# Cross-attention on eight cores: the mask enters the score banks by ScalarE and VectorE copies instead of TensorE products, and the second token tile is projected last

## The chip, the cores and the metric

The kernel runs on all eight NeuronCores of one Trainium2 chip. Each core works on 256 of the 2048 query tokens, and nothing is exchanged between cores. The metric is the device time of the slowest core in microseconds, the median of three runs. Engines are TensorE (PE, with its weight loads as PEld), VectorE (DVE), ScalarE (ACT), GpSimd (POOL) and SyncE (SP), which issues every DMA here.

## The reference

The inputs are x (4, 512, 512), a context (4, 64, 512), an additive mask (4, 1, 512, 64), and the weights and biases of one cross-attention layer with 32 query heads, 8 key/value heads and head size 16, all float32.

```
q = x @ Wq + bq;  k = ctx @ Wk + bk;  v = ctx @ Wv + bv      # k, v: 8 heads of 16
scores = einsum(q, k) / 4 + mask        # 32 heads, 4 share one k head; mask the same for all heads
attn = softmax(scores, axis=-1)         # over the 64 context tokens
out  = einsum(attn, v) @ Wo + bo + x
y    = (out - mean) * rsqrt(var + 1e-6) * gamma + beta       # over 512 columns
```

## The kernel before, in words

A core holds its 256 tokens (T) as two tiles of 128 (NT) and the 32 query heads as four chunks c of 8 heads (NC). For a chunk the scores are computed transposed: the partition is (key head, context token) and the column is the token. A chunk fills two PSUM banks, q = 0 and 1, of 128 partitions by 512 columns. A bank holds four key heads and 32 context tokens on its partitions; its two halves of 256 columns are the two halves of the 64 context tokens. Chunks 0 and 2 use the banks `ps_s[:, 0, q]`, chunks 1 and 3 the banks `ps_s[:, 1, q]`.

Each engine runs a program written out by hand, in order, with semaphores between the engines. TensorE's list (lines 333 to 375) is what orders the work: the projection of the queries (`queries`, L242), the mask (`place_mask`, L257), the scores (`scores`, L265), the subtraction of each row's maximum (`shift`, L277), the weighted values (`outputs`, L297), the transposes (`turn_outputs`, L310) and the output projection (`project`, L318 to L320, where both operands are split into a high and a low part and three products are summed). The chunks are interleaved, so that the maximum of a chunk (VectorE: `peaks` L455, `max_parts` L471 to L477) and its exponentials (ScalarE: `exps` L388) run while TensorE works on another chunk.

The mask is put into a score bank by two products per bank. `mask_pick` is a 0/1 matrix that picks the right context row for each partition; `mask_parts` is the mask split into a high and a low part (ScalarE L422, then VectorE L526). The mask arrives as 256 extra columns of the transfer `first_b`, with each row of its 64 context tokens stored twice. The first product of a bank opens it, with start=True, and the scores are then added.

SyncE issues eleven loads in a row at the start (L186 to L197): `head` (context, Wk and small constants), `first_a` and `first_b` (x transposed with the first chunk of Wq, half of the rows of x each), the next chunk of Wq, Wv, two more chunks of Wq, Wo in two parts, the bias/gamma/beta vectors, and x. Every one of them has 128 rows on both sides.

At the end `project(c, t)` adds chunk c to the output bank of tile t. VectorE then normalises each tile: `measure` (L557, L559), `centre` (L563) and `finish` (L571), with a power on GpSimd between (L611, L613). Before the change tile 1 has its chunk 0 projected early (`project(0, 1)`), ahead of `outputs(3)` of tile 0.

## Time and profile before

| | us |
|---|---|
| median of three runs | 47.47 |
| lowest, highest | 46.74, 48.42 |
| the profiled execution, device time | 47.47 |
| its span, slowest core (7) | 45.6 |
| spans of the eight cores | 44.3 to 45.6 |
| busy: PE, PEld, DVE, ACT, POOL | 34.8, 23.7, 20.7, 14.2, 9.9 |

The profile is of one execution, whose device time is 47.47 us, the same as the median; its span, from the first to the last instruction of the slowest core, is 45.6 us, and the other 1.9 us lie around it. The engines' busy times overlap, so they don't add up to the span. The view to start from is the chain of waits, which goes back from the last instruction to what released it and so names the work that set the end. The timeline tells how long each instruction took and how long its engine had been idle before it.

### The profile page before, as it was taken

What the parts mean: (1) busy time and instruction counts of PE and PEld (TensorE: products, weight loads), DVE (VectorE), ACT (ScalarE), POOL (GpSimd) and SP (SyncE); (2) the same over time, 40 slices, a digit from 0 to 9 for tenths busy, and PEclk for the clock granted to TensorE, in tenths of its full rate; (3) what the DMA queues carried; (4) which work ended last, traced back from release to release, by engine and by line L of the source; (5) the groups of instructions that cost most, each with busy time, mean ns of one, the idle gap of its engine ahead of it and who ended that gap; (6) DMA issues with size and microseconds to landing.
All of it is one profiled execution on the core that took longest, in us unless ns stands there. A gap on an engine that the chain in (4) does not pass through costs nothing.

```text
span 45.6 us, 739 instructions; the slowest of 8 cores (44.3 to 45.6 us)
## 1 busy us (share of the span) xinstructions
PE 34.8 (76%) x276; PEld 23.7 (52%) x276; DVE 20.7 (45%) x52; ACT 14.2 (31%) x30; POOL 9.9 (22%) x20
## 2 busy tenths in 40 slices
PE   2999862729999999999999999999989199600000
PEld 1321822327669946868678885596676188100000
DVE  0000050003039731984299772997080608799700
ACT  3900800024100639144062950966902010000000
POOL 5000100000000000735996000028190000605100
PEclk9999999999999999999999999999999999999655
DMA  0299988999999798950000000000000000005051
GB/s 0 42 249 285 168 232 226 275 289 279 339 314 145 215 357 285 336 205 0 0 0 0 0 0 0 0 0 14 0 0 0 0 0 0 7 0 224 5 176 54
DMA packets 2019, 5.39 MB, mean 118 GB/s; under 512 B 224, under 2 KB 480, under 8 KB 2016
## 3 DMA queue, kind: packets, MB, share of 16 engines
q1 hardware_dynamic: 2016, 5.35, 41.9%
q8 instruction: 2, 0.03, 0.3%
q14 instruction: 1, 0.01, 0.0%
HBM read 4.83 MB, written 0.52 MB: 117 GB/s over the span
## 4 chain that ended last, share of the span: by engine, by line
PE 58%; DMA 18%; DVE 8%; issue 3%; POOL 2%; SPq 2%; POOLq 1%; DVEq 1%; ACT 1%
DMA first_b_sb<-first_b 18%; PE ps_s L265 9%; PE ps_y L242 8%; PE ps_o L297 6%; PE ps_s L257 5%; PE ps_s L277 5%; PE ps_s L242 4%; PE ps_s L297 4%; PE ps_y L318 4%; DVE stats L557 3%; DVE y L571 3%; PE ps_y L320 3%; PE ps_y L319 3%; PE ps_w L242 2%; PE ps_o L224 2%
## 5 line engine op out<-in xcount | busy, mean ns | idle before, releaser
L588 POOL TENSOR_TENSOR wo_lo<-wo_raw,wo_hi 128x512 fp32r<-128x512 f32 x4 | 5.1, 1277 | 20.3 <-ACT wo_hi L407 20.3
L455 DVE TRANSPOSE_TENSOR_REDUCE half_max<-ps_s 128x16 f32<-128x512 f32 x8 | 5.3, 696 | 5.2 <-PE ps_s L265 5.2
L388 ACT ACTIVATE probs<-ps_s 128x512 f32<-128x512 f32 x8 | 4.3, 596 | 5.3 <-PE ps_s L277 5.3
L265 PE MATMUL ps_s<-q_sb,k_blk 64*128 64x256 f32 x32 | 4.5, 402 | 0.0
L318 PE MATMUL ps_y<-wo_hi,o_hi 128*128 128x512 f32 x8 | 3.7, 460 | 1.0 <-DVE o_lo L504 0.9
L512 DVE SCALAR_TENSOR_TENSOR k_blk<-ps_o,early_sb 128x128 f32<-128x128 f32 x2 | 0.6, 344 | 6.1 <-PE ps_o L216 6.1
L265 PEld LDWEIGHTS ps_s<-q_sb,k_blk 64*128 64x128 f32 x32 | 2.8, 186 | 1.2 <-issue 0.8
L320 PE MATMUL ps_y<-wo_hi,o_lo 128*128 128x512 f32 x8 | 3.2, 395 | 0.0
L319 PE MATMUL ps_y<-wo_lo,o_hi 128*128 128x512 f32 x8 | 3.1, 394 | 0.0
L297 PEld LDWEIGHTS ps_o<-v_blk,probs 128*64 128x64 f32 x80 | 2.6, 137 | 0.9 <-issue 0.9
L297 PE MATMUL ps_o<-v_blk,probs 128*64 128x68 f32 x80 | 3.0, 226 | 0.0
L257 PE MATMUL ps_s<-mask_parts,mask_pick 128*128 128x256 f32 x16 | 2.9, 306 | 0.0
L605 POOL TENSOR_TENSOR res<-res,vec_sb 128x512 f32<-128x512 f32 x2 | 2.5, 1271 | 1.2 <-DMA res<-x_n 1.2
L325 PE MATMUL ps_o<-zeros 128*128 128x512 bf16 x6 | 2.8, 634 | 0.0
L407 ACT ACTIVATE wo_hi<-wo_raw 128x512 fp32r<-128x512 f32 x4 | 2.5, 632 | 0.0
L277 PE MATMUL ps_s<-max_rows,neg_pick 128*128 128x512 bf16 x8 | 2.5, 392 | 0.0
L257 PEld LDWEIGHTS ps_s<-mask_parts,mask_pick 128*128 128x128 f32 x16 | 2.1, 189 | 0.4 <-DVE mask_parts L526 0.3
L318 PEld LDWEIGHTS ps_y<-wo_hi,o_hi 128*128 128x128 f32 x8 | 1.5, 187 | 1.6 <-issue 1.5
L242 PE MATMUL ps_y<-first_a_sb,wq_sb 128*128 128x256 f32 x8 | 2.2, 392 | 0.0
L526 DVE TENSOR_TENSOR mask_parts<-first_b_sb,mask_minus_hi 128x256 fp32r<-128x256 f32 x1 | 0.4, 426 | 3.8 <-ACT mask_minus_hi L422 3.8
L242 PE MATMUL ps_w<-first_a_sb 128*128 128x256 f32 x4 | 1.1, 405 | 1.3 <-DMA first_a_sb<-first_a 1.3
L242 PE MATMUL ps_y<-first_b_sb,wq_sb 128*128 128x256 f32 x8 | 2.1, 379 | 0.0
(68 smaller groups left out, 52.7 us busy)
## 6 DMA issues: line engine op xcount, KB each, us to landing
wo_raw<-wo SPq DMA_DIRECT2D x2, 512.0 KB, 12.1
wq_sb<-wq SPq DMA_DIRECT2D x3, 256.0 KB, 9.3
vec_sb<-vec SPq DMA_DIRECT2D x1, 768.0 KB, 13.4
first_b_sb<-first_b SPq DMA_DIRECT2D x1, 512.0 KB, 8.3
res<-x_n SPq DMA_DIRECT2D x1, 512.0 KB, 13.9
early_sb<-head SPq DMA_DIRECT2D x1, 424.5 KB, 3.9
first_a_sb<-first_a SPq DMA_DIRECT2D x1, 384.0 KB, 6.5
wv_id_sb<-wv SPq DMA_DIRECT2D x1, 320.0 KB, 9.1
```

The costliest lines, as they stand in the source:

```text
L242: last = mm(query_bank(c)[:, 0:T], ws, xs, start=k == 0 and c < 2, stop=k == NK - 1, skip_group_check=True)
L257: mm(ps_s[:, c % 2, q, half * T:(half + 1) * T], mask_pick[:, half, :], mask_parts[:], start=half == 0, stop=False, skip_group_check=True)
L265: last = mm(ps_s[:, c % 2, q, half * T:(half + 1) * T], k_blk[rows_of(q), half, :], q_sb[rows_of(q), c, :], start=False, stop=True, skip_g ...
L277: mm(ps_s[:, c % 2, q, :].rearrange("p (h n) -> p h n", h=2), neg_pick[:, q, :], rows, start=False, stop=True, skip_group_check=True).then ...
L297: last = mm(bank[rows_of(j), at:at + KPQ * VW], probs[:, c, q, half, toks], v_blk[:, half, q].rearrange("p g v -> p (g v)"), start=half == ...
L318: mm(ps_y[:, t, :], oh, wo_hi[:, c, :], start=False, stop=False, skip_group_check=True)
L319: mm(ps_y[:, t, :], oh, wo_lo[:, c, :], start=False, stop=False, skip_group_check=True)
L320: last = mm(ps_y[:, t, :], ol, wo_hi[:, c, :], start=False, stop=c == NC - 1, skip_group_check=True)
L325: return mm(bank, zeros[:, 0:1].broadcast_to([P, P]), zeros[:, 0:1].broadcast_to([P, D]), start=True, stop=True, skip_group_check=True)
L388: go(probs[:, c, q].rearrange("p h n -> p (h n)"), ps_s[:, c % 2, q, :], ACT.Exp).then_inc(exp_done, 1)
L455: v.tensor_reduce(half_max[:, q], ps_s[:, c % 2, q, :].rearrange("p (h n r) -> p h n r", h=2, r=BLK), AX.X, ALU.max, apply_transpose=True) ...
L588: gp.tensor_tensor(wo_lo[:, c, :], wo_raw[:, c, :], wo_hi[:, c, :].bitcast(F32), ALU.subtract).then_inc(wo_lo_ready, 1)
```

## The change

The mask now has a tensor of its own, `mask_t`, 32 rows of 512 columns (64 KB): the row is the context token within its half, and the columns are the two halves of the context times the 256 tokens. One transfer behind `first_b` reads this block four times over and fills `mask_sb`, 128 by 512. The head transfer loses 65 columns of constants, and `first_b` loses its 256 mask columns.

TensorE's eight pairs of mask products are gone. In their place four products with zeros at the start open the four score banks (warm-up products go from 6 to 2, so that there are as many in all as before), and `mask_sb` is copied into a bank whole: by VectorE for the two banks of chunk 0, and by ScalarE for the six of chunks 1 to 3. `scores` waits for the copy of its bank. The last product of the queries of chunk 1 now stands behind the values, and two stand before them. All four chunks of tile 1 are projected at the end, and VectorE computes the low parts of the last chunk as soon as each is due.

The core of the diff:

```diff
-WARM_UP = 6
+WARM_UP = 2
...
-        first_sb = [sb("first_a_sb", [P, M_AT]), sb("first_b_sb", [P, M_AT + T])]
-        mask_raw = first_sb[1][:, M_AT:M_AT + T]
+        first_sb = [sb("first_a_sb", [P, M_AT]), sb("first_b_sb", [P, M_AT])]
+        mask_sb = sb("mask_sb", [P, 2 * T])
...
             sp.dma_start(first_sb[1][:], first_b).then_inc(first_in[1], 16)
+            sp.dma_start(mask_sb[:], mask_t.rearrange("(o s) n -> o s n", o=1).broadcast_to([KPQ, HALF, 2 * T])).then_inc(mask_in, 16)
             sp.dma_start(wq_sb[:, 0], wq[0]).then_inc(wq_in[1], 16)
...
             def scores(c):
                 pe.wait_ge(k_ready, 2)
                 pe.wait_ge(q_ready, c + 1)
                 for half in range(2):
                     for q in range(QPC):
+
+                        if half == 0 and c == 0:
+                            pe.wait_ge(first_mask_placed, q + 1)
+                        elif half == 0:
+                            pe.wait_ge(mask_placed, QPC * (c - 1) + q + 1)
...
             queries(0)
-            place_mask(0)
             queries(1, range(0, 1))
             scores(0)
-            queries(1, range(1, NK))
+            queries(1, range(1, 3))
             values()
-            place_mask(1)
+            queries(1, range(3, NK))
             turn_values()
...
             turn_outputs(2)
-            project(0, 1)
             outputs(3, tiles=(0,))
             project(2, 0)
             turn_outputs(3, (0,))
             outputs(3, tiles=(1,))
             project(3, 0)
             turn_outputs(3, (1,))
-            project(1, 1)
-            project(2, 1)
-            project(3, 1)
+            for c in range(NC):
+                project(c, 1)
...
+            def place_mask(c, q):
+
+                if c == 1:
+                    act.wait_ge(s_opened, 2 * QPC)
+                    act.wait_ge(mask_in, 16)
+                if c == 1 and q == 1:
+                    act.wait_ge(q_ready, 2)
+                if c >= 2:
+                    act.wait_ge(exp_done, QPC * (c - 2) + q + 1)
+                go(ps_s[:, c % 2, q, :], mask_sb[:], ACT.Copy).then_inc(mask_placed, 1)
...
             copy_queries(0)
+            place_mask(1, 0)
             copy_queries(1)
+            place_mask(1, 1)
             act.wait_ge(vt_done, 1)
...
             exps(0)
+            for q in range(QPC):
+                place_mask(2, q)
             wo_high(0)
             copy_queries(2)
             wo_high(1)
             exps(1)
+            for q in range(QPC):
+                place_mask(3, q)
             copy_queries(3)
...
-            dve.wait_ge(mask_rounded, 1)
-            v.tensor_tensor(mask_parts[:], mask_raw, mask_minus_hi[:].bitcast(F32), ALU.add).then_inc(mask_ready, 1)
+            dve.wait_ge(s_opened, QPC)
+            dve.wait_ge(mask_in, 16)
+            for q in range(QPC):
+                v.tensor_copy(ps_s[:, 0, q, :], mask_sb[:]).then_inc(first_mask_placed, 1)
```

TensorE around the scores of chunk 0 (`L265` before, `L253` now), before; `first_b_sb` and `first_a_sb` hold x, `ps_w`, `ps_s` and `ps_o` are PSUM banks:

```order
L242 MATMUL ps_w<-first_b_sb 128x256 x2
L257 MATMUL ps_s<-mask_parts,mask_pick 128x256 x4
L242 MATMUL ps_s<-first_a_sb,wq_sb 128x256
L265 MATMUL ps_s<-q_sb,k_blk 128x256 x4
L242 MATMUL ps_s<-first_a_sb,wq_sb 128x256
L242 MATMUL ps_s<-first_b_sb,wq_sb 128x256 x2
L224 MATMUL ps_o<-early_sb,wv_id_sb 128x64 x4
L257 MATMUL ps_s<-mask_parts,mask_pick 128x256 x4
L231 MATMUL ps_o<-wv_id_sb,vt_rep 128x128 x2
L277 MATMUL ps_s<-max_rows,neg_pick 128x512 x2
```

And the same place of the change:

```order
L239 MATMUL ps_w<-first_b_sb 128x256 x2
L239 MATMUL ps_s<-first_a_sb,wq_sb 128x256
L253 MATMUL ps_s<-q_sb,k_blk 128x256 x4
L239 MATMUL ps_s<-first_a_sb,wq_sb 128x256
L239 MATMUL ps_s<-first_b_sb,wq_sb 128x256
L221 MATMUL ps_o<-early_sb,wv_id_sb 128x64 x4
L239 MATMUL ps_s<-first_b_sb,wq_sb 128x256
L228 MATMUL ps_o<-wv_id_sb,vt_rep 128x128 x2
L265 MATMUL ps_s<-max_rows,neg_pick 128x512 x2
```

Both groups of mask products are gone, and the last product of chunk 1's queries stands directly ahead of the transposed values (`vt_rep`).

ScalarE at the same place, before, from the queries of chunk 0 (`ps_w`) to the exponentials of chunk 0 (`probs`):

```order
L422 ACTIVATE mask_minus_hi<-first_b_sb,early_sb 128x256
L383 ACTIVATE q_sb<-ps_w,early_sb 128x256
L383 ACTIVATE q_sb<-ps_s,early_sb 128x256
L426 ACTIVATE vt_rep<-ps_o,early_sb 128x256
L388 ACTIVATE probs<-ps_s 128x512 x2
```

And in the change:

```order
L370 ACTIVATE q_sb<-ps_w,early_sb 128x256
L386 ACTIVATE ps_s<-mask_sb 128x512
L370 ACTIVATE q_sb<-ps_s,early_sb 128x256
L386 ACTIVATE ps_s<-mask_sb 128x512
L421 ACTIVATE vt_rep<-ps_o,early_sb 128x256
L375 ACTIVATE probs<-ps_s 128x512 x2
L386 ACTIVATE ps_s<-mask_sb 128x512 x2
```

The copy into the second bank of chunk 1 stands between that chunk's queries and `vt_rep`, and the split of the mask ahead of the first queries is gone.

VectorE at the end, from the last chunk's weighted values of tile 0 (`ps_o`), before:

```order
L494 TENSOR_TENSOR o_norm<-ps_o,rsum 128x128
L489 RECIPROCAL rsum<-ps_s 128x8
L494 TENSOR_TENSOR o_norm<-ps_s,rsum 128x128
L504 TENSOR_TENSOR o_lo<-ps_s,o_hi 128x128 x2
L557 BN_STATS stats<-ps_y 128x6
```

And in the change:

```order
L493 TENSOR_TENSOR o_norm<-ps_o,rsum 128x128
L503 TENSOR_TENSOR o_lo<-ps_s,o_hi 128x128
L488 RECIPROCAL rsum<-ps_s 128x8
L493 TENSOR_TENSOR o_norm<-ps_s,rsum 128x128
L557 BN_STATS stats<-ps_y 128x6
L559 BN_AGGR mean_var<-stats 128x2
L503 TENSOR_TENSOR o_lo<-ps_s,o_hi 128x128
```

The low part of tile 0 (`o_lo`) no longer waits behind tile 1's reciprocal and division, and that of tile 1 stands behind tile 0's statistics.

## Rows read from the trace of the kernel before

**Rows 1.** The page: span, and the share of its chain of waits by engine.
```profile
span 45.6 us, 739 instructions; the slowest of 8 cores (44.3 to 45.6 us)
...
PE 58%; DMA 18%; DVE 8%; issue 3%; POOL 2%; SPq 2%; POOLq 1%; DVEq 1%; ACT 1%
```

**Rows 2.** The chain of waits, in order of time: start us, us, what.
```profile
1.64 8.31 DMA first_b_sb<-first_b
...
9.99 1.13 PE ps_w L242 x4
...
11.74 0.43 PE ps_s L242 x2
12.17 1.06 PE ps_s L265 x8
13.24 1.49 PE ps_s L242 x6
14.73 0.84 PE ps_o L224 x8
15.57 0.53 PE ps_s L257 x4
...
16.13 0.44 PE ps_o L231 x2
16.57 0.45 PE ps_s L277 x2
...
21.11 0.67 PE ps_s L257 x4
```

**Rows 3.** The page's slices: GB/s that the DMA engines moved, 40 slices of the span.
```profile
GB/s 0 42 249 285 168 232 226 275 289 279 339 314 145 215 357 285 336 205 0 0 0 0 0 0 0 0 0 14 0 0 0 0 0 0 7 0 224 5 176 54
```

**Rows 4.** The page's DMA queues: packets, MB, share of 16 engines' span.
```profile
q1 hardware_dynamic: 2016, 5.35, 41.9%
```

**Rows 5.** DMA issues between 2.0 and 2.3 us: line, KB each, us to landing.
```profile
wq_sb<-wq SPq DMA_DIRECT2D x1, 256.0 KB, 8.7
```

**Rows 6.** SyncE's issues: start us, us, engine, line, what.
```profile
2.10 0.43 SPq L189 DMA_DIRECT2D wq_sb<-wq  x1
```

**Rows 7.** Groups by line and form, one row each: count, busy us, mean ns, idle before.
```profile
L557 DVE BATCH_NORM_STATS2 stats<-ps_y 128x6 f32<-128x512 f32 x2 | 1.4, 689 | 0.0
...
L394 ACT ACTIVATE ps_y<-res 128x512 f32<-128x512 f32 x2 | 1.1, 605 | 0.0
...
L426 ACT ACTIVATE vt_rep<-ps_o,early_sb 128x256 f32<-128x256 f32 x1 | 0.5, 476 | 0.4 <-PE ps_o L224 0.4
```

**Rows 8.** The timeline from 28 us: start us, us, engine, line, operation [idle before].
```profile
28.54 1.09 ACT L388 ACTIVATE probs<-ps_s 128x512 f32<-128x512 f32 x2 [1.62 <-PE ps_s L277]
...
33.77 0.47 PE L318 MATMUL ps_y<-wo_hi,o_hi 128*128 128x512 f32 x1
...
34.75 0.69 PE L297 MATMUL ps_s<-v_blk,probs 128*64 128x68 f32 x16
...
34.85 0.28 ACT L403 ACTIVATE o_hi<-ps_s 128x128 fp32r<-128x128 f32 x1 [1.76 <-PE ps_s L310]
...
35.94 0.28 DVE L504 TENSOR_TENSOR o_lo<-ps_s,o_hi 128x128 fp32r<-128x128 f32 x1
...
36.36 0.47 PE L318 MATMUL ps_y<-wo_hi,o_hi 128*128 128x512 f32 x1 [0.92 <-DVE o_lo L504]
...
37.96 0.69 DVE L557 BATCH_NORM_STATS2 stats<-ps_y 128x6 f32<-128x512 f32 x1
...
39.10 0.39 PE L320 MATMUL ps_y<-wo_hi,o_lo 128*128 128x512 f32 x1
...
40.54 0.69 DVE L557 BATCH_NORM_STATS2 stats<-ps_y 128x6 f32<-128x512 f32 x1
```

**Rows 9.** Core 1, stretches: us, busy of PE, PEld, DVE, ACT, POOL, clock, DMA share, GB/s.
```profile
7.00:11.00 4.00, 3.44 (x10) 2.85 (x11) 0.42 (x1) 0.51 (x1) 0.00 (x0) 0.57 0.97 275
```

**Rows 10.** Core 1, TensorE's timeline.
```profile
7.56 2.08 PE L242 MATMUL ps_w<-first_a_sb 128*128 128x256 f32 x4 [1.33 <-DMA first_a_sb<-first_a]
```

More of the change, by code:

```diff
@@ L43 @@
 E_BV = E_BK + 1
-E_PART = E_BV + 1
-E_NEG = E_PART + 1
+E_NEG = E_BV + 1
 E_HEAD = E_NEG + QPC
 E_VHEAD = E_HEAD + KPQ
-E_SEL = E_VHEAD + KPQ
-E_ALL = E_SEL + S
+E_ALL = E_VHEAD + KPQ
 XW = T + P
@@ L52, with cross_attention @@
 I_AT = NK * P
-def cross_attention(nc, head, first_a, first_b, wq, wv, wo, x_n, vec, out):
+def cross_attention(nc, head, first_a, first_b, mask_t, wq, wv, wo, x_n, vec, out):
     with ExitStack() as ctx:
@@ L124, in cross_attention @@
         zeroed = sem("zeroed")
-        mask_pick_ready = sem("mask_pick_ready")
         neg_pick_ready = sem("neg_pick_ready")
-        mask_rounded = sem("mask_rounded")
-        mask_ready = sem("mask_ready")
+        mask_in = sem("mask_in")
+        s_opened = sem("s_opened")
+        first_mask_placed = sem("first_mask_placed")
+        mask_placed = sem("mask_placed")
         kt_done = sem("kt_done")
@@ L241, in queries @@
                     ws = wq_sb[:, c - 1, k, :] if c else first_sb[k // 2][:, k % 2 * XW + T:(k % 2 + 1) * XW]
-                    last = mm(query_bank(c)[:, 0:T], ws, xs, start=k == 0 and c < 2, stop=k == NK - 1, skip_group_check=True)
+                    last = mm(query_bank(c)[:, 0:T], ws, xs, start=k == 0 and c == 0, stop=k == NK - 1, skip_group_check=True)
                     if k == NK - 1:
                         last.then_inc(q_done, 1)
-            def place_mask(c):
-                if c == 0:
-                    pe.wait_ge(mask_ready, 1)
-                    pe.wait_ge(mask_pick_ready, 1)
-                for q in range(QPC):
-                    if c == 1 and q == 1:
-                        pe.wait_ge(q_ready, 2)
-                    if c >= 2:
-                        pe.wait_ge(exp_done, QPC * (c - 2) + q + 1)
-                    for half in range(2):
-                        mm(ps_s[:, c % 2, q, half * T:(half + 1) * T], mask_pick[:, half, :], mask_parts[:],
-                           start=half == 0, stop=False, skip_group_check=True)
             def scores(c):
@@ L333, in _ @@
             pe.wait_ge(zeros_ready, 1)
+            for c in range(2):
+                for q in range(QPC):
+                    zero_bank(ps_s[:, c, q, :]).then_inc(s_opened, 1)
             for t in range(NT):
@@ L350, in _ @@
             outputs(0)
-            place_mask(2)
             scores(2)
@@ L356, in _ @@
             outputs(1)
-            place_mask(3)
             scores(3)
@@ L524, in _ @@
             k_block()
-            dve.wait_ge(mask_rounded, 1)
-            v.tensor_tensor(mask_parts[:], mask_raw, mask_minus_hi[:].bitcast(F32), ALU.add).then_inc(mask_ready, 1)
+            dve.wait_ge(s_opened, QPC)
+            dve.wait_ge(mask_in, 16)
+            for q in range(QPC):
+                v.tensor_copy(ps_s[:, 0, q, :], mask_sb[:]).then_inc(first_mask_placed, 1)
             dve.wait_ge(zeroed, 1)
@@ L547, in _ @@
             o_low(2)
-            for t in range(NT):
-                invert_sums(3, slice(t, t + 1))
-                divide(3, slice(t, t + 1))
-            for t in range(NT):
-                last_o_low(t)
+            invert_sums(3, slice(0, 1))
+            divide(3, slice(0, 1))
+            last_o_low(0)
+            invert_sums(3, slice(1, 2))
+            divide(3, slice(1, 2))
             def measure(t):
@@ L575, in _ @@
             measure(0)
+            last_o_low(1)
             centre(0)
@@ L621, in early_constants @@
     e[:, E_BV - E_AT] = bv
-    e[:, E_PART - E_AT] = np.where(r >= S, -1, 0)
     for q in range(QPC):
@@ L661 @@
             "first_a": x_wq[:, 0],
-            "first_b": np.concatenate([x_wq[:, 1], np.tile(mask[b, 0, at:at + T].T, (2, 1))], axis=1),
+            "first_b": x_wq[:, 1],
+            "mask_t": mask[b, 0, at:at + T].T.reshape(2, HALF, T).transpose(1, 0, 2).reshape(HALF, 2 * T),
             "x_n": mine.reshape(NT, P, D).transpose(1, 0, 2),
```

9 lines of the change are left out of this document (removed).

## The prediction, as it was made before the change was timed

> **What bounds the kernel now.** I read the page first, then the chain of waits in order of time, the DMA rows, and the timeline where the chain changes engine. The chain is TensorE for 58% of the span and a transfer for 18% [rows 1]. The start waits for `first_b`, which lands at 9.95 us; then come TensorE's pieces, one behind the other, to the last projection [rows 2]. DMA engines stay loaded until about 20 us [rows 3]. At the end it is VectorE: TensorE's last product ends at 39.49, and the second tile's statistics start only at 40.54 [rows 8]. So three things count: when the scores of chunk 0 start (12.17 now), what stands on TensorE's path from there to the last projections, and how the two tiles' ends interlock. The profiled execution took 47.47 us, which is also the median of the three runs; sums are made against it. Between 46.5 and 48.4 us (2% to either side) a run can't be told from no change.
>
> **The transfers.** The first three shrink from 1320.5 to 1160 KB, and the mask's 256 KB comes next, ahead of the next chunk of Wq (256 KB), without which TensorE can't reach the scores. Before, that chunk landed at 2.10 + 8.7 = 10.8 [rows 5, 6], early enough. No row shows a transfer whose source has an outer count of four, so its price has two ends.
>
> Near end: it is dealt over sixteen engines as the others. The mask's last byte is number 1416 KB; 1320.5 KB had landed at 9.95 and 1576.5 KB at 10.8, so it lands at 10.3. Wq lies 96 KB behind where it was, at 256 KB per 0.85 us: 11.1.
>
> Far end: four engines carry it, one for each reading of the block. One engine moves 5.35 MB / (0.419 x 16 x 45.6 us) = 17.5 KB per us [rows 1, 4]. A quarter of the mask, 65.5 KB, takes 3.7 us, and its share of Wq (16.4 KB) 0.94 us. The slices sum to 1.11 MB at 6.84 us and 1.37 MB at 7.98 [rows 3], so a mean engine is done with the new first three (1.19 MB) at 7.2, with the mask at 10.9 and with Wq at 11.9. Before, a mean engine was done with `first_b` (1.35 MB) at 7.9 while the last was done at 9.95: up to 2.05 us more, if the slow one is among the four. That bounds Wq at 11.9 and 13.9 and the mask at 10.9 and 12.95.
>
> I take four engines, for the source as written is four walks over one block of 64 KB, and dealing by walks is the simplest way to cut it; and 12.9 and 11.95, the middle of the bounds. The rows that exist are all of transfers of the other kind, so they don't exclude the near end. The Trainium skill (DMA: Bandwidth & Descriptors, Rules for kernel authors) says that a leading zero-stride broadcast of c copies confines the whole DMA to at most c engines. By that rule it would be 47.7 us below, and without it 45.9 us; no run here shows it yet.
>
> **Start of the scores.** Wq at 12.9, 0.05 for the hand-over and 0.43 for chunk 1's first product [rows 2]: 13.38. The mask at 11.95 plus two copies by VectorE: a 128x512 operation with PSUM on one side took 0.69 us [rows 7]; less for the first, where the second follows, so 0.6 + 0.69 + two hand-overs of 0.05: 13.34. The queries of chunk 0 are long done. The scores start at about 13.4 instead of 12.17: **+1.2**. (Near end: 11.6, -0.6.) The 0.62 us of mask products and the split ahead of them are gone, but they lay in what is now waiting and give nothing of their own.
>
> **From the scores to the shift.** Before: scores end 13.24, shift starts 16.57 [rows 2], 3.33 us. Now TensorE does two products of queries (2/3 of 1.49, 1.0), the values (0.84) and the third (0.5). Then ScalarE, one after the other: the copy of the queries 0.48, the mask copy 0.60, `vt_rep` 0.48 [rows 7], and four hand-overs of 0.05: 1.76. Then the transposes, 0.44 [rows 2]. In all 4.5 us: **+1.2**. The mask copy priced here is ScalarE's only row of this form, 128x512 from memory into a bank. The maximum stays hidden: the shift followed the transposes at once (16.13 + 0.44).
>
> **Later mask placements.** That of chunk 2 took 0.67 us on the chain [rows 2], that of chunk 3, of the same form, as much: -1.34. The scores then follow a product of another shape directly, which I charge with 0.1 each: **-1.1**. ScalarE takes the four copies: 2 x 1.1 us behind exponentials; it idled 1.62 us before the exponentials of chunk 2 [rows 8]. Its work before those grows by 1.1, so 0.5 us of cover is left; if it were gone, each further 0.1 us would be paid.
>
> **The end.** Projection of chunk 2, tile 0, starts at 33.77 as before relative to its exponentials, for it waits for ScalarE's high and VectorE's low parts; taking `project(0, 1)` (0.7 us) out ahead of it only turns work into waiting. Then 0.94 us of it, a transpose (0.11) and weighted values to 35.4. The last high part is done at 34.85 + 0.28 = 35.13, but its low part stood behind a reciprocal and a division, at 35.94, and the projection of chunk 3 began at 36.36 [rows 8]. Now the low part is ready at about 35.46, and the projection starts at 35.6: **-0.8**. From that start to the second tile's statistics it was 40.54 - 36.36 = 4.18 us, by VectorE. Now TensorE: 0.94 for the three products, 0.12 for the transpose, twelve products of tile 1 at 0.235 = 2.82, hand-over 0.05: 3.93. VectorE's own list is shorter: 0.98 until the first tile's statistics, 2.58 from there on as before (37.96 to 40.54), and some 0.1 for the low part put in between, whose rest a wait for GpSimd hides. **-0.25**. From there the same to the end.
>
> Sum: 1.2 + 1.2 - 1.1 - 0.8 - 0.25 = +0.25. The products that open the banks replace warm-up products one for one, and SyncE's extra issue (0.43) delays issues whose transfers wait 8.7 us anyhow: nothing for either. **Forecast 47.7 us**, no measurable change; with Wq at 11.9 to 13.9 the case spans 46.7 to 48.7.
>
> **Rivals.** 1. *The transfer spreads over all engines, or the four are fast ones.* The start gains 0.6 instead of losing 1.2: 47.7 - 1.8 = 45.9 us, faster. For it: every transfer in the rows does so. Against: none has this source.
>
> 2. *TensorE's clock falls in the new wait.* Between the queries of chunk 0 and Wq's landing TensorE would have nothing for some 2.5 us. Core 1 had this even before: idle 1.33 us ahead of its first queries, it ran the four products in 2.08 us where core 7 took 1.13 [rows 2, 10], and its mean granted clock was 0.57 from 7 to 11 us, part of it at 1.2 GHz instead of 2.4 [rows 9]. That lost 4 x 0.43 = 1.7 us of full clock, which lay beside the wait for `first_b`. Behind a later start it lies on the path. I take 1.3 of the 1.7: 49.0 us, slower. It decides (beyond 48.4) once 0.7 us is lost, 1.4 us at half clock. Against: seven of eight cores kept the full clock through two shorter waits.
>
> 3. *ScalarE becomes the bound.* If a copy into a bank costs 0.85 instead of 0.6, the detour ahead of `vt_rep` adds 0.25 and the cover before chunk 2's exponentials is gone: some 48.3 us.
>
> **How the numbers follow.** Four engines with the full clock 0.40 (47.7; 46.7 to 48.7). Four engines with the low clock 0.28 (49.0). Spread over all 0.24 (45.9). ScalarE 0.08 (48.3). Faster: 0.23 of rival 1 and 0.03 of the forecast's lower edge, 0.26. Slower: 0.26 of rival 2, 0.07 of the forecast, 0.03 of rival 3, 0.36. Within 2%: 0.38. The range reaches from rival 1's 45.8 to 49.3.
>
> **What would show it.** In the profile after: when `mask_sb` and Wq's second chunk land (12.0 and 12.9 against 10.3 and 11.1); the start of the scores (13.4 or 11.6); scores to shift 4.5 us; TensorE's granted clock between 10 and 17 us; chunk 3's projection of tile 0 starting about 1.8 us after chunk 2's; TensorE, no longer VectorE, releasing the second tile's statistics. A mask that lands at 10.3 makes the first step wrong, and with it the forecast.

## The result: slower by about 11%

| | before | after |
|---|---|---|
| median of the runs, us | 47.30 (46.74 to 48.42) | 52.72 (51.92 to 53.95) |
| ratio, with 95% interval | 1 | 1.110 (1.085 to 1.135) |
| profiled execution, us | 47.47 | 53.16 |
| span, slowest core | 45.6 | 51.4 |
| span, the eight cores | 44.3 to 45.6 | 49.5 to 51.4 |
| mean granted clock of TensorE, cores | 0.917 to 0.987 | 0.849 to 0.921 |

The forecast was 47.7, the range 45.8 to 49.3. The measured time lies outside it, on the side of rival 2.

The page of the changed kernel, core 6, which was the slowest: the span, the granted clock in 40 slices (tenths of full speed), the chain's shares by engine, and the groups in which mask and Wq are waited for (form and count | busy us, mean ns | idle before, its releaser).

```profile
span 51.4 us, 715 instructions; the slowest of 8 cores (49.5 to 51.4 us)
...
PEclk9999999996555555555599999999999999999975
...
PE 47%; DMA 19%; DVE 13%; ACT 6%; SPq 4%; issue 3%; POOLq 1%; DVEq 1%; POOL 0%; ACTq 0%
...
L239 PE MATMUL ps_s<-first_a_sb,wq_sb 128*128 128x256 f32 x4 | 2.4, 714 | 3.1 <-DMA wq_sb<-wq 3.1
...
L386 ACT ACTIVATE ps_s<-mask_sb 128x512 f32<-128x512 f32 x6 | 3.4, 604 | 2.2 <-DMA mask_sb<-mask_t 2.1
L527 DVE COPY ps_s<-mask_sb 128x512 f32<-128x512 f32 x2 | 1.3, 689 | 5.4 <-DMA mask_sb<-mask_t 5.4
```

Read the clock row first. From slice 11 to slice 20 TensorE is granted 1.2 GHz instead of 2.4. The transfer at the head of the chain has the share that it had, 19% against 18% [rows 1], but it is Wq's now and no longer `first_b`'s [rows 2], with 3.1 us of idle TensorE ahead of the products that need it. The two copies of a mask tile cost what they were priced at, 0.604 us on ScalarE and 0.689 on VectorE.

Core 6 is an extreme of this one execution: it stayed at 1.2 GHz until 25.7 us. Every ratio in this document leaves out the executions in which one half of the chip's cores was held back by a lower clock or which were over 1.5% above the fastest of their kernel, while medians and ranges are of all of them. The ratio of the changed kernel rests on two, of 51.92 and 52.27 us, with slowest cores of 50.1 and 50.5 us, and of neither is there a trace. So I read core 4 of the profiled execution, whose span is also 50.5 us. It stood at 1.2 GHz twice. In the two executions on which the ratio rests, five of the sixteen cores had spans of only 47.4 to 48.1 us, at mean clocks of 0.954 to 0.959, so not every core is as late as core 4; the slowest one is the time.

Core 4 of the changed kernel in stretches of 3 us: us, busy us and count of TensorE, its weight loads, VectorE, ScalarE and GpSimd, granted clock, DMA share, GB/s.

```profile
9.00:12.00 3.00, 0.28 (x2) 0.00 (x0) 0.00 (x0) 0.47 (x1) 0.00 (x0) 1.00 1.07 241
12.00:15.00 3.00, 2.07 (x6) 1.33 (x8) 1.29 (x2) 0.60 (x1) 0.00 (x0) 0.56 1.05 344
15.00:18.00 3.00, 3.00 (x11) 1.90 (x10) 1.67 (x4) 0.00 (x0) 0.00 (x0) 0.50 0.99 286
18.00:21.00 3.00, 2.03 (x11) 1.63 (x9) 0.65 (x3) 0.82 (x2) 0.00 (x0) 0.80 0.44 180
21.00:24.00 3.00, 2.30 (x12) 1.53 (x12) 0.42 (x1) 2.25 (x6) 0.00 (x0) 0.76 0.02 7
24.00:27.00 3.00, 3.00 (x12) 1.97 (x8) 2.34 (x4) 1.04 (x2) 1.89 (x2) 0.67 0.02 5
```

The clock is full (1.00) while TensorE waits, busy 0.28 of 3 us, and falls at 12.3 us, just before the work resumes. The next 3 us have it at 0.50 with TensorE busy throughout: each of those products takes twice its time. It comes back at about 19 us and falls again at 22.6, right after the second wait.

The same core's timeline of TensorE and ScalarE: start us, us, engine, line, operation [idle before, its releaser].

```profile
12.93 1.22 PE L239 MATMUL ps_s<-first_a_sb,wq_sb 128*128 128x256 f32 x2 [3.65 <-DMA wq_sb<-wq]
14.09 2.08 PE L253 MATMUL ps_s<-q_sb,k_blk 64*128 64x256 f32 x8
...
20.07 0.47 ACT L370 ACTIVATE q_sb<-ps_s,early_sb 128x256 f32<-128x256 f32 x1 [6.89 <-PE ps_s L239]
20.66 0.60 ACT L386 ACTIVATE ps_s<-mask_sb 128x512 f32<-128x512 f32 x1
21.19 0.46 ACT L421 ACTIVATE vt_rep<-ps_o,early_sb 128x256 f32<-128x256 f32 x1
21.70 0.44 PE L228 MATMUL ps_o<-wv_id_sb,vt_rep 128*128 128x128 f32 x2 [1.67 <-ACT vt_rep L421]
21.98 0.61 PE L265 MATMUL ps_s<-max_rows,neg_pick 128*128 128x512 bf16 x2
22.52 2.05 PE L253 MATMUL ps_s<-q_sb,k_blk 64*128 64x256 f32 x8
```

Both falls have a wait ahead of them that the change made: 3.65 us for Wq, and 1.67 us for ScalarE's detour (queries, mask copy, `vt_rep`). The eight score products then take 2.08 and 2.05 us; before they took 1.06 [rows 2].

All eight cores fell a first time, between 11.3 and 14.4 us; seven fell a second time, between 20.4 and 22.6 us. Before, one core of eight had fallen ahead of 40 us [rows 9].

By stages, the times of the same first products and statistics on core 7 before and core 4 after, with the forecast (the stage before plus the terms of the sum, the placements' -1.1 in two halves), and with a kernel of the next section (e3_fill, core 4) in which the clock never falls:

| stage, us | before | forecast | after | e3_fill |
|---|---|---|---|---|
| scores of chunk 0 start | 12.10 | 13.3 | 14.09 | 13.69 |
| to the first shift | 4.31 | 5.5 | 7.89 | 5.80 |
| to the second shift | 6.36 | 5.8 | 7.44 | 6.21 |
| to the third | 5.34 | 4.8 | 4.67 | 4.67 |
| to the fourth | 2.67 | 2.7 | 2.67 | 2.67 |
| to the second tile's statistics | 9.76 | 8.7 | 8.68 | 8.67 |
| sum: second statistics start at | 40.54 | 40.8 | 45.44 | 41.71 |

The forecast column holds to 0.1 us from the second shift on. Everything that went wrong lies ahead of it, between 12 and 29 us. One row holds more than the clock: the 5.80 of e3_fill is taken apart in the account of the prediction below.

### The profile page after: what moved, and what is told of

The parts are those of the page before. It is cut to its first block, busy times and chain, and to the rows that moved or that the text cites. A ratio compares the mean times of both kernels' runs of the same rounds, so it can differ in the third digit from the quotient of the medians.

```text
span 51.4 us, 715 instructions; the slowest of 8 cores (49.5 to 51.4 us)
## 1 busy us (share of the span) xinstructions
PE 38.2 (74%) x260; PEld 24.9 (48%) x260; DVE 22.8 (44%) x53; ACT 16.4 (32%) x34; POOL 9.9 (19%) x20
## 4 chain that ended last, share of the span: by engine, by line
PE 47%; DMA 19%; DVE 13%; ACT 6%; SPq 4%; issue 3%; POOLq 1%; DVEq 1%; POOL 0%; ACTq 0%
DMA wq_sb<-wq 19%; PE ps_s L253 10%; PE ps_s L239 8%; PE ps_s L265 5%; PE ps_y L306 4%; PE ps_y L239 3%; PE ps_y L308 3%; PE ps_y L307 3%; PE ps_o L221 3%; DVE half_max L454 3%; DVE max_cols L472 2%; DVE max_cols L474 2%; PE ps_s L285 2%; PE ps_o L285 2%; ACT probs L375 2%
## 5 line engine op out<-in xcount | busy, mean ns | idle before, releaser
L589 POOL TENSOR_TENSOR wo_lo<-wo_raw,wo_hi 128x512 fp32r<-128x512 f32 x4 | 5.1, 1272 | 28.5 <-ACT wo_hi L405 28.5
L253 PE MATMUL ps_s<-q_sb,k_blk 64*128 64x256 f32 x32 | 6.4, 537 | 0.0
L253 PEld LDWEIGHTS ps_s<-q_sb,k_blk 64*128 64x128 f32 x32 | 3.8, 254 | 2.1 <-issue 1.5
L239 PE MATMUL ps_s<-first_a_sb,wq_sb 128*128 128x256 f32 x4 | 2.4, 714 | 3.1 <-DMA wq_sb<-wq 3.1
L386 ACT ACTIVATE ps_s<-mask_sb 128x512 f32<-128x512 f32 x6 | 3.4, 604 | 2.2 <-DMA mask_sb<-mask_t 2.1
L527 DVE COPY ps_s<-mask_sb 128x512 f32<-128x512 f32 x2 | 1.3, 689 | 5.4 <-DMA mask_sb<-mask_t 5.4
L265 PE MATMUL ps_s<-max_rows,neg_pick 128*128 128x512 bf16 x8 | 2.9, 453 | 0.4 <-DVE max_rows L476 0.4
L239 PEld LDWEIGHTS ps_s<-first_a_sb,wq_sb 128*128 128x128 f32 x4 | 1.0, 310 | 4.1 <-DMA wq_sb<-wq 3.5
L370 ACT ACTIVATE q_sb<-ps_s,early_sb 128x256 f32<-128x256 f32 x1 | 0.5, 474 | 7.7 <-PE ps_s L239 7.7
L313 PE MATMUL ps_s<-zeros 128*128 128x512 bf16 x4 | 1.9, 628 | 0.9 <-POOL zeros L591 0.9
## 6 DMA issues: line engine op xcount, KB each, us to landing
wo_raw<-wo SPq DMA_DIRECT2D x2, 512.0 KB, 14.4
wq_sb<-wq SPq DMA_DIRECT2D x3, 256.0 KB, 10.6
```

The source lines that it names most:

```text
L239: last = mm(query_bank(c)[:, 0:T], ws, xs, start=k == 0 and c == 0, stop=k == NK - 1, skip_group_check=True)
L253: last = mm(ps_s[:, c % 2, q, half * T:(half + 1) * T], k_blk[rows_of(q), half, :], q_sb[rows_of(q), c, :], start=False, stop=True, skip_g ...
L265: mm(ps_s[:, c % 2, q, :].rearrange("p (h n) -> p h n", h=2), neg_pick[:, q, :], rows, start=False, stop=True, skip_group_check=True).then ...
L386: go(ps_s[:, c % 2, q, :], mask_sb[:], ACT.Copy).then_inc(mask_placed, 1)
L589: gp.tensor_tensor(wo_lo[:, c, :], wo_raw[:, c, :], wo_hi[:, c, :].bitcast(F32), ALU.subtract).then_inc(wo_lo_ready, 1)
```

## The experiments

Every kernel was timed beside the kernel before on the same chip; ratios are to that, with 95% intervals. The kernel before had medians of 47.28, 47.55 and 46.91 us beside e1 to e4, f1 to f4 and g1 to g4. The theory on trial: four engines carry the mask, so Wq lands late, and in the waits TensorE's clock falls, which costs more than the waits. Rivals: reading one block four times is slow in itself; the new order costs; ScalarE's or VectorE's work costs.

### e1_spread: the mask stored in 128 rows, dealt over sixteen engines

```diff
-sp.dma_start(mask_sb[:], mask_t.rearrange("(o s) n -> o s n", o=1).broadcast_to([KPQ, HALF, 2 * T]))
+sp.dma_start(mask_sb[:], mask_t)
-"mask_t": block,
+"mask_t": np.tile(block, (KPQ, 1)),
```

> The changed kernel with the mask stored as 128 rows of 512 columns (four copies of the 64 KB block laid out in memory), so that source and destination of its transfer both have 128 rows. Bytes moved into the core and everything else stay. Theory A (the transfer by four engines is the root: it delays the mask and Wq by some 1.5 us, and the wait that it makes lets TensorE's clock fall): the mask lands at 10.3 instead of 12.0 and Wq at 11.1 instead of 12.4 to 12.9, scores of chunk 0 start at about 11.6, the granted clock stays at 1.0 on most cores until the end, and the time is 45.9 to 47 us. Theory B (the root is ScalarE's detour between the scores and the shift, which leaves TensorE idle for 1.6 us and drops the clock by itself): landings move but the clock still falls and the time stays above 49 us.

Measured 47.33 us (46.63 to 47.95), ratio 1.005 (0.996 to 1.015), 0.3 us above the range expected. The mask landed at 8.7 to 9.4 us and Wq at 9.4 to 10.6, where in the changed kernel they landed at 11.9 to 12.5 and 12.4 to 12.9. The records of Wq's semaphore show the same from inside. In the changed kernel, core 4, twelve of its sixteen parts had landed by 9.02 us, and the last four came at 12.18 to 12.89, behind the mask's four at 11.54 to 12.48; in e1_spread, core 4, all sixteen came between 8.54 and 10.11. So 5.4 us of median come and go with the layout of one 256 KB transfer, everything else of the change in place. The time is still no better than before. Six cores had spans of 43.1 to 44.1 us, below the kernel before. Two had 45.0 and 45.1: there the clock fell in ScalarE's detour. The slowest core's page, slices of the granted clock:

```profile
PEclk9999996558999996558999999999999999999997
```

Core 7 fell twice, at 7.1 us (its wait for `first_a`) and at 17.3 us.

### f2_four: four transfers of 32 rows from the one block

```diff
-sp.dma_start(mask_sb[:], mask_t ... broadcast_to([KPQ, HALF, 2 * T])).then_inc(mask_in, 16)
+for g in range(KPQ):
+    sp.dma_start(mask_sb[g * HALF:(g + 1) * HALF], mask_t).then_inc(mask_in, 16)
```

(The waits for `mask_in` became 16 * KPQ.)

> The changed kernel, with the one transfer that reads the 64 KB block four times over split into four transfers of 32 rows each, which read the same block. Same source, same bytes, same destination; only the outer count of each access is 32 on both sides instead of 4 against 128. Theory A (what matters is over how many engines a transfer is dealt): the mask lands at 9 to 10.5 us as with 128 rows, 46.8 to 47.8 us in all. Rival (reading one block four times over at once is itself slow): the mask still lands near 12 us and the time stays above 50 us.

Measured 48.12 us (47.73 to 49.58), with no ratio, and 0.3 us above the range expected. The clock fell here too, on cores 4, 5 and 7, with spans of 45.5 to 46.0 us; the five on which it didn't fall had 44.1 to 44.6. The landings decide: mask at 9.1 to 10.5 us, Wq at 10.3 to 11.2. Memory still holds 64 KB and it is still read four times, yet the lateness is gone. That rules out the rival that reading one block four times is slow; it is how the transfer is dealt over the engines. Three more issues, of 0.42 to 0.53 us, delay Wq's own issue: in the chain of waits of the slowest core (start us, us, what) it goes out at 4.07 instead of 2.86.

```profile
2.11 0.43 SPq L186
...
4.07 7.05 DMA wq_sb<-wq
```

### e2_extra4 and f4_extra16: the transfer alone, in the kernel before

Both are the kernel before with one more transfer of 256 KB ahead of Wq's, into a tile that nothing reads; they differ only in the source.

```diff
+sp.dma_start(mask_sb[:], mask_t.rearrange("(o s) n -> o s n", o=1).broadcast_to([KPQ, HALF, 2 * T]))   # e2_extra4
+sp.dma_start(mask_sb[:], mask_t)    # f4_extra16, 128 rows
```

> The kernel before, with one transfer more: the 64 KB mask block read four times over into a tile that nothing uses, issued behind first_b and ahead of Wq as in the change; a last wait for it stands ahead of the stores. Theory A (transfer is the root): Wq lands at 12.5 to 13 instead of 10.8, the scores start at some 13 to 13.5, the clock falls on several cores, 48.5 to 50.5 us. Theory B (the copies and ScalarE's detour are the root): Wq's landing costs what it has in bytes, within 1 us of the kernel before, 47.3 to 48.3 us.

> The kernel before, with one unused transfer more behind first_b, of the same 256 KB as in the second experiment, but from 128 rows of memory instead of one block of 32 read four times over. It is the control for that experiment (51.4 us). Theory A (number of engines): Wq lands about 0.9 us later than before at most (11.7 on core 7's rows), scores start at most 0.2 to 0.9 us later, 47.3 to 48.3 us. Rival (256 KB more ahead of Wq are what costs): 50 us or more.

The four-fold reading: 51.41 us, 0.9 above the range expected, ratio 1.093 (1.058 to 1.127). The plain one: median 48.58 us, ratio 1.006 (0.9995 to 1.013). The intervals are apart. By the ratios the same bytes cost nothing measurable over sixteen engines and 4.4 us over four; by the medians of all executions 1.0 us and 4.1. Both are in a kernel with none of the change's other parts. The chain of waits of e2_extra4 on its slowest core (start us, us, what):

```profile
2.10 0.69 SPq L191
...
2.84 10.59 DMA wq_sb<-wq
...
13.47 1.22 PE ps_s L246 x2
```

The same view of f4_extra16:

```profile
2.11 0.43 SPq L191
...
2.58 8.65 DMA wq_sb<-wq
...
11.27 0.70 PE ps_s L246 x2
```

Wq takes 10.59 us against 8.65, although its own transfer is the same in both. The issue of the four-fold one also took 0.69 us of SyncE against 0.43. The clock again: cores 0 and 2 of e2_extra4 kept it through the wait and had spans of 47.1 and 47.3 us; the six whose clock fell, at 11.1 to 14.9 us, had 48.6 to 49.8. So the fall costs about 1.7 us here (a median of 48.9 us against 47.2), and the length of the wait does not settle whether it comes: core 2 kept the clock through 3.13 us and core 0 through 2.63, while core 7 was idle for 2.25 us and fell (and for 1.75 us ahead of `first_b`'s products, core 0 for 0.67).

### g3_fill_first and e3_fill: products of zeros in the waits

Both are the changed kernel with the transfer untouched; TensorE gets 12 products of zeros ahead of the queries of chunk 1 (g3_fill_first), and in e3_fill also 6 ahead of `turn_values`. They go to a bank opened with zeros, to which they add nothing.

```diff
 queries(0)
+warm_up(ps_y[:, 0, :], 12)
 queries(1, range(0, 1))
 ...
 queries(1, range(3, NK))
+warm_up(ps_y[:, 0, :], 6)      # e3_fill alone
 turn_values()
```

> The changed kernel with its transfer by four engines, and the twelve products of zeros in the first wait alone (before chunk 1's first product), none ahead of the transposes. With both it took 48.8 us, with neither 52.7. Theory (each wait drops the clock by itself, the first one more often): the first fall is gone on all cores, the second stays on some of them at 17 to 22 us, and the slowest core sets 49.5 to 50.8 us. Rival (the second fall only follows from the first): 48.2 to 48.8 us, since six products less stand in the way.

> The changed kernel with products of zeros in TensorE's two waits: twelve (2.6 us at full clock) between the queries of chunk 0 and Wq's first product, six (1.3 us) ahead of the transposes of the values. They write an output bank that is open and not yet used. The transfer by four engines stays. Theory A with the clock as the larger part of the loss: landings as in the changed kernel (12.0, 12.4 to 12.9), but the granted clock stays at 1.0; scores start at 13.4, scores to shift 4.5 us, and the time is near the sum of the prediction, 47.7 to 48.8 us (the upper part if two subtractions of VectorE still take 1.2 us beside GpSimd's long operations). Rival (the low clock costs little, the loss is in the waits themselves): above 50.5 us.

| kernel | median, us | ratio | falls of the clock before 40 us |
|---|---|---|---|
| changed kernel | 52.72 | 1.110 (1.085 to 1.135) | eight cores, seven of them twice |
| g3_fill_first | 50.03 | 1.062 (1.053 to 1.072) | cores 1 and 7, once, at 19.5 and 19.4 us |
| e3_fill | 48.84 | 1.045 (1.019 to 1.070) | none |

The first fill is worth 0.048 of the ratio, 2.3 us, and its interval is apart from the changed kernel's. In g3_fill_first the two cores that fell had spans of 47.7 and 47.6 us against 45.7 to 46.7 on the others. The second fill removes these falls; its worth by the ratios is 0.8 us, but the intervals overlap, so its size rests on the spans (about 1 us). Together 3.1 us of 47.3 by the ratios. By the stages (after, core 4, against e3_fill, core 4): 0.40 + 2.09 + 1.23 = 3.7 us.

e3_fill, core 4, in the stretches in which the changed kernel's core 4 was at 0.50 to 0.80:

```profile
9.00:12.00 3.00, 3.00 (x15) 1.35 (x13) 0.00 (x0) 0.47 (x1) 0.00 (x0) 1.00 1.06 260
12.00:15.00 3.00, 2.12 (x11) 1.29 (x10) 1.36 (x3) 0.60 (x1) 0.00 (x0) 1.00 1.11 383
15.00:18.00 3.00, 2.95 (x17) 2.35 (x18) 2.25 (x6) 0.42 (x1) 0.00 (x0) 1.00 1.02 247
18.00:21.00 3.00, 2.64 (x16) 1.25 (x14) 0.42 (x1) 2.13 (x6) 0.00 (x0) 1.00 0.39 149
```

Same waits, same landings (Wq at 12.2 to 13.0 us), clock 1.00 throughout. What is left, 48.8 us, is the change at full clock, 1.1 us over the forecast. This and g3_fill_first show the clock as cause, not as a companion of the lateness: nothing else was changed.

### f1_spread_fill: both causes taken away

e1_spread with 2 products of zeros at the first place and 6 at the second.

> The changed kernel with the mask stored as 128 rows (as in the first experiment), and products of zeros in TensorE's two waits: two between the queries of chunk 0 and chunk 1's first product, six ahead of the transposes of the values. In the experiment without them six of the eight cores had spans of 43.1 to 44.1 us and the two whose clock fell at 16 to 17 us had 45.0 and 45.1, and the slowest core is the time. Theory (after the transfer is mended, the clock that falls in ScalarE's detour ahead of the values is what keeps the change from being faster): all cores at 43.1 to 43.6 us, time 45.1 to 45.7, some 4% faster than the kernel before. Rival (the spread between cores is something else, as when their data land): slowest core still at 45, time 46.8 to 47.5.

Measured 46.07 us (45.81 to 46.69), ratio 0.977 (0.968 to 0.986): faster than before, no core's clock fell before the end. Against e1_spread (1.005) the intervals are apart: 1.3 us were the clock, in a kernel whose waits are shorter. Against e3_fill (1.045), also at full clock, 3.2 us by the ratios and 2.8 by the medians are the late landing itself. It missed the expectation by some 0.4 us; the cores at 43.9 to 44.0 us had two operations of VectorE of 1.2 us one behind the other, the others one there and one later. That led to f3_pool.

### f3_pool: GpSimd's additions held back from VectorE's maxima

e3_fill, with GpSimd waiting for the maxima of chunk 1 before its residual additions.

```diff
 pool.wait_ge(vec_in, 16)
+pool.wait_ge(max_ready, 2)
 for t in range(NT):
     gp.tensor_tensor(res[:, t, :], res[:, t, :], vec_sb[:, 0, :], ALU.add)
```

> The changed kernel with the zero products in both waits (as in the experiment before, 48.8 us, where two subtractions of VectorE on the maxima of chunk 1 took 1.2 us each instead of 0.19), and GpSimd's two additions to the residual held back until those maxima are ready. Theory (a small VectorE operation on memory is held until a long GpSimd operation that runs beside it ends): the two take 0.2 to 0.3 us again, the shift of chunk 1 comes right behind the scores of chunk 2, and the time falls by about 0.5 us, to 48.2 to 48.5. Rival (their length has another cause, or is hidden anyway): unchanged at 48.8 us.

The timeline of e3_fill on core 4, VectorE and GpSimd, where the maxima of chunk 1 are taken (columns as above):

```profile
22.54 0.19 DVE L472 TENSOR_TENSOR max_cols<-half_max 128x16 f32<-128x16 f32 x1
22.63 1.27 POOL L591 TENSOR_TENSOR wo_lo<-wo_raw,wo_hi 128x512 fp32r<-128x512 f32 x1 [18.21 <-ACT wo_hi L407]
22.77 1.18 DVE L474 TENSOR_TENSOR max_cols<-max_cols 128x16 f32<-128x16 f32 x1
23.86 2.50 POOL L608 TENSOR_TENSOR res<-res,vec_sb 128x512 f32<-128x512 f32 x2
23.98 1.18 DVE L476 TENSOR_TENSOR max_cols<-max_cols 128x16 f32<-128x16 f32 x1
```

And of f3_pool, slowest core:

```profile
22.77 1.27 POOL L591 TENSOR_TENSOR wo_lo<-wo_raw,wo_hi 128x512 fp32r<-128x512 f32 x1 [17.64 <-ACT wo_hi L407]
22.91 1.18 DVE L474 TENSOR_TENSOR max_cols<-max_cols 128x16 f32<-128x16 f32 x1
24.12 0.19 DVE L476 TENSOR_TENSOR max_cols<-max_cols 128x16 f32<-128x16 f32 x1
...
24.96 2.51 POOL L609 TENSOR_TENSOR res<-res,vec_sb 128x512 f32<-128x512 f32 x2 [0.92 <-DVE max_rows L478]
...
26.78 0.74 DVE L472 TENSOR_TENSOR max_cols<-half_max 128x16 f32<-128x16 f32 x1
27.43 1.27 POOL L591 TENSOR_TENSOR wo_lo<-wo_raw,wo_hi 128x512 fp32r<-128x512 f32 x1
27.55 1.20 DVE L474 TENSOR_TENSOR max_cols<-max_cols 128x16 f32<-128x16 f32 x1
```

An operation of 128x16 that takes 0.19 us alone takes 1.18 to 1.20 when it starts 0.12 to 0.14 us behind one of GpSimd of 1.27, and ends 0.05 us after it. With GpSimd's additions moved, the second slow one is 0.19 us again, and the collision comes back at the maxima of chunk 2. The stage to the second shift got 0.5 us shorter (5.70 against 6.22), the one to the fourth 0.2 longer (2.90 against 2.67): 0.3 net. By time, 48.53 us and 1.026 (1.015 to 1.037), no different from e3_fill within the intervals. So the collision is shown by the trace, its worth of a few tenths here only by stages.

The Trainium skill (SBUF — State Buffer, SBUF: two separate sides) says that VectorE and GpSimd share a port pair, which the first to start holds for its whole instruction, and that an operation of VectorE with two operands in SBUF is of the kind that needs it. By that rule the trace agrees: the operation of VectorE outlasts GpSimd's each time.

### e4_tail: the tail alone, in the kernel before

```diff
-project(0, 1)
 outputs(3, tiles=(0,))
 ...
 turn_outputs(3, (1,))
-project(1, 1)
-project(2, 1)
-project(3, 1)
+for c in range(NC):
+    project(c, 1)
```

(VectorE's inversions, divisions and low parts are ordered by tile, as in the changed kernel.)

> The kernel before with the end of the change alone: all four chunks of tile 1 projected last, low part of tile 0 ahead of tile 1's reciprocal, that of tile 1 behind tile 0's statistics. My sum: projection of chunk 3 of tile 0 starts 0.8 us earlier behind that of chunk 2, and 0.25 us more from there to the second statistics: 1.0 us faster than the kernel before, 46.2 to 46.6 us. Rival (the 0.7 us of the moved projection only comes back at the end): within 0.3 us of the kernel before.

Measured 46.83 us (45.55 to 48.2), ratio 0.979 (0.942 to 1.017): unclear by time. In the trace, core 0, from the scores of chunk 3 to the second statistics: 12.41 us against 13.49 before, 1.08 us less, where the sum had 1.05. The term is shown as a stage, not as a time.

### g1_order_fill, g2_order: ScalarE turns the values before it places the mask

e1_spread with two lines of ScalarE's list exchanged; g1_order_fill has 2 and 3 products of zeros besides.

```diff
 copy_queries(1)
-place_mask(1, 1)
 act.wait_ge(vt_done, 1)
 ...vt_rep...
+place_mask(1, 1)
 exps(0)
```

> The same as the kernel beside it in this group without any products of zeros in the waits. If the shorter wait ahead of the transposes (about 1.0 instead of 1.6 us) is enough to keep the clock by itself: equal to it, 45.4 to 45.9 us. If the clock falls on some core in most executions all the same: the slowest core is 1 to 2 us later, 46.4 to 47.5 us.

> The changed kernel with the mask stored as 128 rows, ScalarE's vt_rep ahead of the mask copy into the second bank of chunk 1, and products of zeros in TensorE's waits (two before chunk 1's first product, three ahead of the transposes of the values). The detour between the scores and the shift loses one copy, 0.6 us by its row, so against the version with the old order (46.1 us, scores to shift 5.46 us from start to start) the shift of chunk 0 comes 0.6 us earlier: 45.4 to 45.7 us. Rival (the copy moved behind vt_rep holds up the exponentials of chunk 0 or the scores of chunk 1 by as much): 46.1 us.

g2_order: 46.46 us, ratio 0.982 (0.977 to 0.987). g1_order_fill: 45.86, ratio 0.961 (0.952 to 0.969). The exchange alone, against e1_spread, is worth 0.024 of the ratio, 1.1 us, with intervals apart. It shortens TensorE's wait ahead of the transposes from 1.67 us to 0.93, and on no core of its profile did the clock fall before the end. So g2_order came out where it was expected for a falling clock, but in its profile for another reason: the three slowest cores, 4, 6 and 7 (44.1 to 44.4 us against 42.2 to 42.7), have, besides the slow operations of VectorE in chunk 2's maxima, a further one in chunk 3's, at 28.5 to 28.8 us, and their stage from the third shift to the fourth takes 4.2 to 4.4 us instead of 2.7 to 2.9. Core 6 of g1_order_fill (44.2 us, the others 42.2 to 43.1) has the same, and its fourth shift waits for it (columns as above):

```profile
30.41 0.63 PE L265 MATMUL ps_s<-max_rows,neg_pick 128*128 128x512 bf16 x2 [1.12 <-DVE max_rows L478]
```

Collisions that cost tenths elsewhere go with 1.6 us on these cores. g1_order_fill's timeline (core 6) shows the detour that the mask copy has left:

```profile
14.50 0.47 ACT L372 ACTIVATE q_sb<-ps_s,early_sb 128x256 f32<-128x256 f32 x1 [3.44 <-PE ps_s L239]
14.87 0.47 ACT L422 ACTIVATE vt_rep<-ps_o,early_sb 128x256 f32<-128x256 f32 x1
15.23 0.60 ACT L388 ACTIVATE ps_s<-mask_sb 128x512 f32<-128x512 f32 x1
...
15.39 0.44 PE L228 MATMUL ps_o<-wv_id_sb,vt_rep 128*128 128x128 f32 x2 [0.28 <-ACT vt_rep L422]
```

From the queries' copy to the transposes it is 0.89 us, where core 4 of the changed kernel took 1.63.

### g4_best: the best of these together

g1_order_fill, with GpSimd's list dealt around VectorE's maxima and ScalarE's second residual copy put between the two high parts.

```diff
+pool.wait_ge(max_ready, 2)
+add_bias(0)
+pool.wait_ge(max_ready, 3)
+wo_low(1)
+add_bias(1)
+wo_low(2)
+wo_low(3)
...
-place(1)
...
-for t in range(NT):
-    last_o_high(t)
+last_o_high(0)
+place(1)
+last_o_high(1)
```

> The first kernel of this group with GpSimd's list dealt around VectorE's small operations: the addition to the residual of tile 0 after the maxima of chunk 1, the low part of Wo's second piece and the addition of tile 1 after the maxima of chunk 2, and ScalarE's copy of tile 1's residual put between its last two high parts. In the version before it on each core one or two subtractions took 1.2 us beside GpSimd, 0.5 us on the path on three of eight cores (44.0 against 43.1 to 43.5), and the slowest core counts: 0.4 to 0.8 us faster than the first kernel of this group, 44.7 to 45.2 us. Rival (the collision moves on to the maxima of a later chunk): within 0.2 us of it.

Measured **44.77 us** (44.5 to 46.39), ratio 0.954 (0.949 to 0.958), against 46.91 before on the same chip: it beats both kernels, the changed one by 8 us. Each core has one slow operation of VectorE left, at 18.7 to 19.3 us beside GpSimd's first. Against g1_order_fill (0.961) the intervals overlap, so that the last 0.3 us come from these two edits is not shown by time. In its profile no core has the long stage of g2_order's three: from the third shift to the fourth it is 2.67 us on all eight, and the fourth shift no longer waits (core 7). Which of the two edits does it was not tried by itself.

```profile
29.00 0.62 PE L265 MATMUL ps_s<-max_rows,neg_pick 128*128 128x512 bf16 x2
```

## Why the prediction was wrong, step by step

**The transfer: right.** Mask at 11.9 to 12.5 us and Wq at 12.4 to 12.9 on the eight cores, against 11.95 and 12.9. The choice of four engines over sixteen was the right one; that the middle of bounds 2 us wide was hit is in part luck. The records of the mask's semaphore show one update at 3.1 to 3.2 us, right behind the issue, and then four, from 10.5 us on, where a transfer over sixteen engines shows sixteen. The Trainium skill (DMA: Bandwidth & Descriptors, Why a DMA increments its semaphore by 16 and not by 1) makes the number of engines the largest one up to sixteen that divides the outermost counts of both sides; for a count of four that is four, and by that rule the trace agrees. Rival 1, 45.9 us, is what happened in e1_spread plus fills (46.07), that is with the other layout.

**The start of the scores: right, up to the clock.** 13.3 to 14.1 us on the eight cores, against 13.4; e3_fill 12.8 to 13.7. Of the 0.7 us above 13.4 on core 4, 0.4 are the clock (14.09 against 13.69 in e3_fill): the first product of chunk 1 ran at half of it. The rest is there at full clock too: Wq landed 0.1 us later than summed, and the scores started 0.63 us after that product did, where 0.43 had been read from the chain of waits.

**Scores to shift: 0.3 short at full clock, 2.4 short as measured.** Summed 1.2 us over the old 4.31 of the stage table; e3_fill has 5.80, +1.5. Core 4 of the changed kernel has 7.89. ScalarE's three operations took 0.47, 0.60 and 0.46 us, as priced. The 0.3 lies with VectorE's second copy for chunk 0, which the sum had finished by the time the scores start. In e3_fill, core 4:

```profile
12.69 1.29 DVE L529 COPY ps_s<-mask_sb 128x512 f32<-128x512 f32 x2 [6.39 <-DMA mask_sb<-mask_t]
13.69 1.47 PE L253 MATMUL ps_s<-q_sb,k_blk 64*128 64x256 f32 x8
```

The mask landed at 12.59 us, so the second copy ended at 13.98, after TensorE had begun the scores, and the eight products took 1.47 us instead of the 1.14 of f1_spread_fill, where the mask is early. There the stage is 5.46 to 5.47 us on every core, the +1.2 of the sum.

**The clock: the step that failed.** The forecast took it as full, and the rival charged 1.3 us of at most 1.7. Two things were wrong in it. The bound came from core 1 before, a wait of 1.33 us with one stretch of about 3.4 us at half clock [rows 9, 10]; here the first stretch at half clock lasted from 12.3 to about 19 us on core 4, twice as long, as on four other cores (on cores 1, 2 and 7 it was 3.4 us again), and lay on the path. And the rival had one fall: the second wait, 1.67 us for ScalarE's detour, which my own sum contained as 1.76 us of ScalarE's time, brought a second one on seven cores. Measured: 2.3 us for the first and 0.8 for the second by the ratios, 3.7 together by the stages of core 4, and by the same sum 2.9 to 3.9 on the others but core 6, 5.3. The argument "against", that seven of eight cores kept the clock through two shorter waits, said little of the new ones of 2.9 to 3.65 us (summed as 2.5) and 1.67 us: the longest idle time of TensorE in the rows was 1.33 us [rows 10], and behind that one the clock did fall; the longest through which a core of that profile kept it was 1.39 us (core 4). With eight cores timed by the slowest, a fall on a single core counts in full; the chance of it had to be asked for eight cores, not for one.

**Collision of VectorE and GpSimd: not in the sum.** To the second shift it was summed 0.55 us shorter than before; at full clock it was 0.15 shorter, for two operations of 1.2 us now stood in chunk 1's maxima on TensorE's path. Before, core 7 had there one of 0.36 us and at chunk 2's one of 0.58. A price of 0.4 us; by f3_pool, 0.3 to 0.5.

**Later placements and the tail: right.** To the third shift 0.67 us shorter against 0.55 summed. Shift to second statistics 1.08 shorter against 1.05. In the chain of waits of core 6 after:

```profile
40.44 0.48 PE ps_y L306
...
42.27 0.47 PE ps_y L306
...
45.86 0.24 PE ps_y L308
46.12 0.71 DVE stats L557
```

Chunk 3's projection starts 1.83 us after chunk 2's, forecast 1.8, before 2.59 [rows 8]. From there to the statistics it is 3.85 us, forecast 3.93, before 4.18; and TensorE's last product releases them, no longer VectorE's list. ScalarE's cover before the exponentials of chunk 2 held, so rival 3 did not come about.

Adding up on core 4, between the forecast's 40.8 and 45.44 us: 3.7 us of clock (45.44 against e3_fill's 41.71), and 0.9 at full clock (41.71 against 40.8), which are 0.4 in the start, 0.3 in the wait for VectorE's second mask copy and 0.4 of collision, less 0.2 in the later stages. The range failed with it: it ended at 49.3, because the rival's price was cut below its own bound, and that bound knew one fall.

What stays open: what decides whether the clock falls in a given wait, as e2_extra4's cores 0 and 7 show it; and whether the clock's share is nearer to 3.7 us (stages of one core) or to 3.1 (ratios, with two executions of the changed kernel).

## What to carry to other kernels

Before a wait of TensorE is priced, write down for each one how long it is, what TensorE did before it, and what work stands behind it on the path: here a wait of 1.67 us in ScalarE's detour cost 0.8 us (ratios) to 1.2 us (stages) beyond its length, and one of 3.65 us some 2.3 to 2.5 us beyond its own. Products of zeros in a wait that can't be removed are cheap to try (18 of them took 52.7 us to 48.8), and with eight cores they guard the slowest one. A transfer whose source is a small block read several times saves memory and can pay in engines: give its destination and source the same 128 rows outermost, or issue it once for each copy at 0.42 to 0.53 us of SyncE, and look what queues behind it. Look also for operations of GpSimd beside VectorE's short ones, which held up three of eight cores in g2_order.

## What the runs showed of the hardware

- A 256 KB transfer on four engines landed about 3 us later than on sixteen (11.9 to 12.5 against 8.7 to 9.4 us), and the sixteen-engine transfer queued behind it landed 1.8 to 3.5 us later, core by core, though its own bytes are dealt as before: twelve of its sixteen parts were in by 10.4 us on every core, the last four not before 11.3. The issue of the four-engine transfer took 0.69 us of SyncE instead of 0.43.
- TensorE's clock, full through a wait with 0.28 us of work in 3, fell to 1.2 GHz 0.6 us before the work resumed (changed kernel, core 4), and the busiest 3 us then ran at 0.50. It fell after waits of 1.67 us on seven cores of eight in the changed kernel (which had come back to full clock shortly before), on two of eight in g3_fill_first, in e1_spread and in f2_four, and on none in g2_order, where the wait is 0.93 us. On one core of e2_extra4 it held through 3.13 us.
- An operation of VectorE over 128x16 with both operands in memory took 1.18 to 1.20 us instead of 0.19 when an addition of GpSimd over 128x512 (1.27 us) had begun 0.12 us before it. On the slowest cores of g2_order, a stage of 2.7 us took 4.2 to 4.4 with such an operation in it.
